# Sums of the softmax rows sent through the ring of the maxima, with four PSUM banks, and added up by VectorE

## The edit

The maxima's ring has four banks; the bank of the sums is gone. Turns of the ring are counted in a new table, in which each pair's sums take a turn behind the units of their step. TensorE no longer accumulates the sums over a chunk: each pair's product with ones starts afresh in its turn of the ring. VectorE copies the first pair of a chunk into the sums' SBUF buffer, and adds each further pair to it there. ScalarE's copy of the sums is gone, and GpSimd and the stores wait on the ring's counters.

```diff
--- before.py
+++ after.py
@@ -306,7 +306,7 @@
 CHUNK_END = [STEPS.index((c, (c + 1) * CH // P - 1)) + 1 for c in range(CPB)]
 ROWS = 3 * HD
 RING = 5
-SB, MB = 3, 3
+SB, MB = 3, 4
 TPC = CH // P
 ROWS_AFTER = 5
 LEAD = 20
@@ -385,10 +385,27 @@
     return range(FIRST[x], FIRST[x + 1]) if x < TOTAL else range(0)
 
 
+def turns():
+
+
+    turn, units, pairs = 0, [], {}
+    for x in range(-1, TOTAL + SUM_LAG):
+        for n in range(EARLY) if x < 0 else units_at(x):
+            units.append(turn)
+            turn += 1
+        if 0 < x - SUM_LAG + 1 < TOTAL and (x - SUM_LAG + 1) % 2 == 1:
+            pairs[x - SUM_LAG + 1] = turn
+            turn += 1
+    return units, pairs
+
+
 def step_of_rows(p, c):
 
     n = UNITS.index((p, ("rows", c)))
     return next((x for x in range(TOTAL) if FIRST[x] <= n < FIRST[x + 1]), -1)
+
+
+UNIT_TURN, SUMS_TURN = turns()
 
 
 def place(x):
@@ -445,7 +462,6 @@
         wo_in = probs[:, 0:4, :, :].rearrange("p r h c -> p (r h c)").rearrange("p (k d) -> p k d", k=KT)
         ps_s = ctx.enter_context(nc.psum_tensor("ps_s", [P, SB, CH], F32))
         ps_o = ctx.enter_context(nc.psum_tensor("ps_o", [P, CH], F32))
-        ps_l = ctx.enter_context(nc.psum_tensor("ps_l", [P, CH], F32))
         ps_m = ctx.enter_context(nc.psum_tensor("ps_m", [P, MB, CH], F32))
 
         causal_ready = sem("causal_ready")
@@ -458,9 +474,7 @@
         masked = sem("masked")
         pv_done = sem("pv_done")
         added = sem("added")
-        summed = sem("summed")
         o_copied = sem("o_copied")
-        l_copied = sem("l_copied")
         o_stored = [sem(f"o_stored{i}") for i in range(2)]
         l_stored = [sem(f"l_stored{i}") for i in range(2)]
         m_ready = sem("m_ready")
@@ -505,7 +519,7 @@
 
             def load_rows(p, c):
 
-                sp.wait_ge(m_used, UNITS.index((p, ("rows", c))) + 1 + MB)
+                sp.wait_ge(m_used, UNIT_TURN[UNITS.index((p, ("rows", c)))] + 1 + MB)
                 for half in range(2):
                     sp.dma_start(q_st[ROWS + half:ROWS + half + 1, c, :, :].rearrange("a h (t q) -> a (h t) q", q=P).bitcast(F32),
                                  max_rows[:, half, :].bitcast(F32)).then_inc(rows_loaded, DMA)
@@ -522,7 +536,7 @@
                 p, c, _, _ = place(x)
                 b, g = divmod(p, KV)
                 n = p * CPB + c
-                sp.wait_ge(l_copied, n + 1)
+                sp.wait_ge(m_used, SUMS_TURN[x] + 1 + MB)
                 sp.dma_start(att_l[b, g * GRP:(g + 1) * GRP, c * CH:(c + 1) * CH], l_sb[0:P:HD, n % 2, :]).then_inc(l_stored[n % 2], DMA)
 
             sp.dma_start(wo_rows[:, :], perm).then_inc(wo_index_in, DMA)
@@ -586,20 +600,11 @@
                     act.wait_ge(o_stored[n % 2], n // 2 * DMA)
                 act.activation(o_sb[:, n % 2, :], ps_o[:, :], ACT.Copy).then_inc(o_copied, 1)
 
-            def copy_l(x):
-                n = x // NSTEP * CPB + place(x)[1]
-                act.wait_ge(summed, x // 2 + 1)
-                if n >= 2:
-                    act.wait_ge(l_stored[n % 2], n // 2 * DMA)
-                act.activation(l_sb[:, n % 2, :], ps_l[:, :], ACT.Copy).then_inc(l_copied, 1)
-
             for x in range(TOTAL + SUM_LAG):
                 if x < TOTAL:
                     exps(x)
                 if ends_chunk(x - LAG):
                     copy_o(x - LAG)
-                if ends_chunk(x - SUM_LAG + 1):
-                    copy_l(x - SUM_LAG + 1)
 
         @block.gpsimd
         def _(pool):
@@ -630,7 +635,7 @@
                 if kt * P >= c * CH:
                     pool.wait_ge(masked, diagonals_to(x))
                 if x >= 5:
-                    pool.wait_ge(summed, x // 2 - 1)
+                    pool.wait_ge(m_ready, SUMS_TURN[x - 4] + 1)
                 if first < off:
                     pool.tensor_copy(pairs[:, x // 2 % 2, :, first:off], probs[:, (x - 1) % RING, :, first:off])
                 for i in range(2):
@@ -654,21 +659,22 @@
             def unit(n):
 
                 p, (j, t, g) = UNITS[n]
-                bank = n % MB
+                turn = UNIT_TURN[n]
+                bank = turn % MB
                 w = min(CH, (t + 1) * P - g * CH)
                 if g == t * P // CH:
-                    wait_apart(dve, m_ready, n + 1, dve_passed)
+                    wait_apart(dve, m_ready, turn + 1, dve_passed)
                     dve.tensor_tensor_reduce(scratch[:, bank, 0:w], ps_m[:, bank, 0:w], causal[:, CH - w:CH], 1.0, LOWEST,
                                              ALU.add, ALU.max, part_max[:, j, t, g:g + 1]).then_inc(m_used, 1)
                 else:
-                    dve.wait_ge(m_ready, n + 1)
+                    dve.wait_ge(m_ready, turn + 1)
                     dve.tensor_reduce(part_max[:, j, t, g:g + 1], ps_m[:, bank, 0:w], AX.X, ALU.max).then_inc(m_used, 1)
                 if (j, t, g) == (GRP - 1, (c := t // TPC) * TPC + TPC - 1, c):
                     finish(p, c, n)
 
             def finish(p, c, n):
 
-                dve.wait_ge(m_used, n + 1 + MB)
+                dve.wait_ge(m_used, UNIT_TURN[n] + 1 + MB)
                 dve.tensor_reduce(neg_max[:, :, :], part_max[:, :, c * TPC:(c + 1) * TPC, :], AX.X, ALU.max, negate=True).then_inc(max_found, 1)
 
             def rows(n):
@@ -676,11 +682,26 @@
                 before = p * CPB + c
                 if before:
                     dve.wait_ge(rows_loaded, ROW_LOADS * DMA * before)
-                dve.wait_ge(m_ready, n + 1)
-                turned = ps_m[0:GRP * TPC, n % MB, 0:P]
+                dve.wait_ge(m_ready, UNIT_TURN[n] + 1)
+                turned = ps_m[0:GRP * TPC, UNIT_TURN[n] % MB, 0:P]
                 dve.tensor_copy(max_rows[:, 0, :], turned).then_inc(max_cut, 1)
                 dve.wait_ge(max_cut, before + 1)
                 dve.tensor_tensor(max_rows[:, 1, :], turned, max_rows[:, 0, :].bitcast(F32), ALU.subtract).then_inc(m_used, 1)
+
+            def sums_of(x):
+
+                p, c, kt, _ = place(x)
+                off = place(x - 1)[3]
+                n, turn = p * CPB + c, SUMS_TURN[x]
+                total = l_sb[:, n % 2, off:CH]
+                dve.wait_ge(m_ready, turn + 1)
+                if kt == 1:
+                    if n >= 2:
+                        dve.wait_ge(l_stored[n % 2], n // 2 * DMA)
+                    dve.tensor_copy(total, ps_m[:, turn % MB, off:CH]).then_inc(m_used, 1)
+                else:
+                    dve.wait_ge(m_used, SUMS_TURN[x - 2] + 1 + MB)
+                    dve.tensor_tensor(total, ps_m[:, turn % MB, off:CH], total, ALU.add).then_inc(m_used, 1)
 
             def maxima(ns):
                 for n in ns:
@@ -692,8 +713,10 @@
                 dve.wait_ge(wo_hi_done, i + 1)
                 dve.tensor_tensor(wo_lo[:, k, m:m + CH], ps_s[:, i % SB, :], wo_hi[:, k, m:m + CH].bitcast(F32),
                                   ALU.subtract).then_inc(wo_split, 1)
-            for x in range(TOTAL):
+            for x in range(TOTAL + SUM_LAG):
                 maxima(units_at(x))
+                if x - SUM_LAG + 1 in SUMS_TURN:
+                    sums_of(x - SUM_LAG + 1)
                 if x == TOTAL - LEAD + 4:
                     dve.wait_ge(sums_in, DMA)
                     invert(dve, sums[:, :], parts, inverted)
@@ -702,8 +725,8 @@
         def _(pe):
             def unit(n):
                 p, one = UNITS[n]
-                bank = n % MB
-                pe.wait_ge(m_used, n + 1)
+                bank = UNIT_TURN[n] % MB
+                pe.wait_ge(m_used, UNIT_TURN[n] + 1)
                 if one[0] == "rows":
                     pe.wait_ge(max_found, p * CPB + one[1] + 1)
                     pe.transpose(ps_m[0:GRP * TPC, bank, 0:P], neg_max[:, :, :].rearrange("p j t -> p (j t)"),
@@ -742,15 +765,13 @@
                 ins.then_inc(pv_done, 1)
 
             def pair_sums(x):
-                p, c, kt, _ = place(x)
-                off = place(x - 1)[3]
-                if kt == 1 and x > 1:
-                    pe.wait_ge(l_copied, p * CPB + c)
+                off, turn = place(x - 1)[3], SUMS_TURN[x]
+                pe.wait_ge(m_used, turn + 1)
                 pe.wait_ge(added, 2 * (x // 2 + 1))
                 for j in range(GRP):
-                    ins = pe.matmul(ps_l[j * HD:(j + 1) * HD, off:CH], ones[:, :], pairs[:, x // 2 % 2, j, off:CH],
-                                    start=(kt == 1), stop=ends_chunk(x), skip_group_check=True)
-                ins.then_inc(summed, 1)
+                    ins = pe.matmul(ps_m[j * HD:(j + 1) * HD, turn % MB, off:CH], ones[:, :], pairs[:, x // 2 % 2, j, off:CH],
+                                    start=True, stop=True, skip_group_check=True)
+                ins.then_inc(m_ready, 1)
 
             pe.wait_ge(ident_in, DMA)
             pe.wait_ge(ones_ready, 1)
@@ -777,7 +798,7 @@
                     done = upto
                 if 0 <= x - LAG < TOTAL:
                     values(x - LAG)
```

(2 more changed lines are left out.)

## The computation

```python
q = apply_rope(q, 0); k = apply_rope(k, 0)
k = jnp.repeat(k, GROUP, axis=1)          # GROUP = 4
v = jnp.repeat(v, GROUP, axis=1)
scores = jnp.einsum('bhqd,bhkd->bhqk', q, k) / math.sqrt(HEAD_DIM)
scores = jnp.where(causal[None, None, :, :], scores, jnp.float32(-1e+20))
attn = jax.nn.softmax(scores, axis=-1)
out = jnp.einsum('bhqk,bhkd->bhqd', attn, v)
```

## Where the time went without the edit

| what | value |
|---|---|
| median of three runs | 3489.07 us |
| profiled execution, its own time / its span | 3486.45 us / 3484.7 us |
| mean granted TensorE clock | 0.975 |
| TensorE busy, whole span | 3322.1 us (95%) |
| stretch 1500 to 1700 us (attention), of 200 us: TensorE / VectorE / ScalarE / GpSimd busy | 199.16 / 138.22 / 119.80 / 137.67 us, clock 1.00 |
| stretch 700 to 900 us, of 200 us: the same | 198.81 / 137.76 / 118.05 / 137.07 us, clock 1.00 |
| L751, matmuls of the sums, 320 pairs | 2560 instructions, 306.9 us busy |
| L579, exponentials | 2560, mean 542 ns |

### Its profile

One profiled execution on the slowest core, in us unless ns is written; L12 is line 12 of the kernel. 1 busy time (PEld: TensorE's weight loads), 2 busy tenths in 40 slices (PEclk: granted clock), 3 DMA queues, 4 the chain that ended last, 5 costly groups with the idle time before them and its releaser, 6 DMA issues. The chain is left out here.

```text
span 3484.7 us, 50518 instructions
## 1 busy us (share of the span) xinstructions
PE 3322.1 (95%) x18618; PEld 1952.8 (56%) x18618; DVE 2092.6 (60%) x4451; ACT 1644.0 (47%) x3086; POOL 2090.0 (60%) x1463
## 2 busy tenths in 40 slices
PE   6999997999999999999999999999999799996995
PEld 5888885545445545545545545545544488882442
DVE  3223224766666666666666666666665256653885
ACT  2111110556556656656656656556556321214873
POOL 2444443466767767667667667666667645541775
PEclk9999997899999999999999999999999899998997
DMA  4443445111101101101101101101100334323231
GB/s 152 130 148 111 128 119 157 38 32 44 50 25 51 50 23 53 50 23 53 50 23 53 50 23 53 50 21 56 50 18 31 119 103 150 125 98 145 97 121 73
DMA packets 157782, 256.60 MB, mean 74 GB/s; under 512 B 45824, under 2 KB 54272, under 8 KB 155744
## 3 DMA queue, kind: packets, MB, share of 16 engines
q1 hardware_dynamic: 145888, 215.61, 20.2%
q0 software_dynamic: 11648, 37.76, 3.3%
HBM read 153.70 MB, written 98.57 MB: 72 GB/s over the span
## 5 line engine op out<-in xcount | busy, mean ns | idle before, releaser
L579 ACT ACTIVATE probs<-ps_s 128x512 f32<-128x512 f32 (+3 forms) x2560 | 1204.9, 542 | 775.9 <-PE ps_s L729 705.6
L638 POOL TENSOR_TENSOR pairs<-probs 128x1024 f32<-128x1024 f32 (+2 forms) x640 | 1228.7, 1940 | 478.2 <-ACT probs L579 478.2
L665 DVE TENSOR_REDUCE part_max<-ps_m 128x1 f32<-128x512 f32 x1536 | 1000.8, 684 | 374.4 <-PE ps_m L719 374.1
L729 PE MATMUL ps_s<-q_st,k_st 98*128 98x512 f32 (+3 forms) x2560 | 984.7, 397 | 7.6 <-ACT probs L579 6.1
L719 PE MATMUL ps_m<-k_st,q_st 96*128 96x512 f32 (+3 forms) x2560 | 955.0, 395 | 32.5 <-DMA ident<-identity 21.7
L729 PEld LDWEIGHTS ps_s<-q_st,k_st 98*128 98x128 f32 x2560 | 480.9, 189 | 548.3 <-ACT probs L579 260.7
L661 DVE CUSTOM_DVE_ANT_0 scratch<-ps_m,causal 128x128 f32<-128x128 f32 (+3 forms) x1024 | 485.9, 484 | 259.6 <-PE ps_m L719 256.8
L719 PEld LDWEIGHTS ps_m<-k_st,q_st 96*128 96x128 f32 x2560 | 489.6, 192 | 231.8 <-DVE part_max L665 95.5
L740 PE MATMUL ps_o<-probs,v_st 128*32 128x512 f32 (+3 forms) x5120 | 600.9, 541 | 0.5 <-POOL probs L622 0.5
L751 PE MATMUL ps_l<-pairs,ones 128*32 128x512 f32 (+1 forms) x2560 | 306.9, 551 | 0.9 <-POOL pairs L638 0.9
L251 DVE SCALAR_TENSOR_TENSOR prod<-ps_qk,bqk,trig 128x512 f32<-128x512 f32 x160 | 109.0, 744 | 294.9 <-POOL halves L217 161.7
(11 more groups left out here) (97 smaller groups left out, 3318.8 us busy)
## 6 DMA issues: line engine op xcount, KB each, us to landing
qk_halves<-halves SPq DMA_DIRECT2D x160, 256.0 KB
q_st<-qk_halves SPq DMA_DIRECT2D x64, 512.0 KB, 4.8
x_in<-x_chunks SPq DMA_DIRECT2D x8, 2048.0 KB, 11.6
q_st<-qk_halves SPq DMA_DIRECT2D x64, 256.0 KB, 3.5
att_o<-o_sb SPq DMA_DIRECT2D x64, 256.0 KB, 2.4
x<-z SPq DMA_DIRECT2D x32, 512.0 KB, 5.6
x<-x SPq DMA_DIRECT2D x32, 512.0 KB, 6.9
att<-att_o SPq DMA_DIRECT2D x7, 2048.0 KB, 8.4
```

The source lines that it names most:

```text
L579: act.activation(probs[:, x % RING, j, off:CH], ps_s[:, n % SB, off:CH], ACT.Exp, scale=HD ** -0.5).then_inc(exp_done, 1)
L638: pool.tensor_tensor(pairs[:, x // 2 % 2, heads, off:CH], probs[:, (x - 1) % RING, heads, off:CH], probs[:, x % RING, heads, off:CH], ALU. ...
L665: dve.tensor_reduce(part_max[:, j, t, g:g + 1], ps_m[:, bank, 0:w], AX.X, ALU.max).then_inc(m_used, 1)
L729: pe.matmul(ps_s[:, n % SB, off:CH], k_st[0:ROWS + 2, p % 2, kt * P:(kt + 1) * P], q_st[0:ROWS + 2, c, j, off:CH], start=True, stop=True). ...
```

## On the chip

The kernel now needs 2.5% less time.

The changed kernel takes 3399.58 us, the median of four runs (3398.17 to 3400.66), against 3487.72 us for the kernel before on the same chips: a ratio of 0.9747, 95% interval 0.9735 to 0.9759.

What follows compares the result with a forecast made beforehand. The prediction took TensorE to bound attention, with weight loads held by VectorE. Its sum was 3489 - 38 for waits removed + 5 for waits that remain, about 3456 us, range 3425 to 3490 us.

Steps and rivals of the forecast that it cites:

- TensorE sets the pace: In attention TensorE was taken to bound the kernel: busy 199.16 of 200 us, against 138.22 for VectorE.
- its busy time hides holds: TensorE's busy time in attention includes weight loads of the maxima's matmuls waiting 497 times, 147.2 us, for VectorE.
- the fourth bank would remove most waits: In the maxima's ring, a slack of one reduction, about 0.68 us, exceeds a typical wait of 0.30 us.
- the price of one wait: Attention's weight loads: 0.14 us lost per wait, 70 us for 497 waits; half taken, 35 to 40 us.
- that very case: A 256-column matmul followed by the next after 0.12 us, or 0.26 us where the load waited 0.24 us.
- The halving: Half of the 70 us for attention's waits was taken, as longer matmuls cover more: 35 to 40 us.
- the forecast's own 497 waits: Weight loads of the maxima's matmuls in attention waiting for VectorE to free a bank, 147.2 us together.
- The 5 us that the sum set aside: Allowance of 5 us for waits that remain in attention's steps with five units.
- VectorE's additions would be harmless: VectorE's 320 copies or additions, 220 us, fall where it waits for TensorE; it gets about 80% busy.
- the delay of 0.4 us: VectorE's additions delay the next step's first unit by some 0.4 us, less than the 0.68 us slack.
- The strongest way to the other side: VectorE's bursts and slowed GpSimd additions lengthen load waits, 0.1 us in 320 pairs: about 3520 us; chance of slower 0.09.
- ScalarE's copies were off the path: Leaving out ScalarE's 64 copies of the sums gains nothing on the path.

## Afterwards

### Why the prediction had the right cause and too small a size

The change gives the ring of the row maxima a fourth PSUM bank, and pays for it by sending the softmax sums through the same ring, with VectorE adding them up. It made the kernel 88 us faster (ratio 0.9747, 0.9735 to 0.9759), where 33 us were forecast (3456 us, with a range of 3425 to 3490 us). The account below prices the work between the first and the last score of attention, which became 87.1 us shorter; the rest of the kernel changed by about 1 us.

**Main cause: TensorE's weight loads no longer wait for VectorE to free a bank.** The fourth bank alone, with the sums kept out of the ring and ScalarE's copies in place, took 3401.9 us, the same gain as the whole change. The move of the sums alone, with three banks, took 3485.2 us against 3489.4 us for the kernel before on that chip. And with three banks and nothing moved, reductions that read half the columns took 3406.8 us. So the gain comes when the bank is free earlier, by one more bank or by a shorter reduction, and not otherwise.

**That TensorE sets the pace, and that its busy time hides holds, was right.** From 1500 to 1700 us it was "busy" 199.16 us before and 199.91 after, for 1231 and 1292 matmul records. Over the whole kernel its busy time fell by 80 us with the same 18618 matmuls. What was held is named only at the weight loads.

**That the fourth bank would remove most waits was right.** From the first score to the last they fell from 513 (154.4 us) to 109 (25.7 us).

**The step that failed is the price of one wait.** The prediction read 0.14 us lost for a load that had waited 0.24 us, from the start of the matmul ahead of the held one to the start of the held one, and then took half of it as an estimate, 0.07 us for each of 497 waits, 35 to 40 us in all, 38 in its sum. Both halves of that step were wrong:

- The interval was cut off too early. A held unit loses time behind it as well: in that very case the next matmuls came 0.42 us after it, where 0.33 us follow a unit that was not held. The hold cost 0.23 us, nearly all of the wait. Normally the weights load while the matmul ahead runs: where a 512-column unit between two scores was free, its load began 232 ns ahead of its matmul, and where it was held, 2 ns ahead. So the load itself comes onto the path. The Trainium skill, page "TensorE: Matmul & The Clock Gate", section "Step-by-step: what each phase is for", says that TensorE pulls weight loads ahead of running matmuls, so that the next tile's weights load meanwhile, while the matmuls keep their order. The trace agrees, with the 232 ns.
- The halving had no row behind it; without it the sum would have come to 3424 us, still 24 us too slow. Held 512-column units cost 178 ns between two 512-column scores and 130 ns ahead of the values with a 512-column score in front; with a 256-column score in front they cost 246 ns. From the first score to the last, 87.1 us were won for 404 waits fewer, 0.22 us each: three times the 0.07 us, and about two thirds of the 128.7 us by which the waits fell. At that price the forecast's own 497 waits would have been about 107 us, of which some eight in ten go away.

The 5 us that the sum set aside for waits that remain were too few as well: halving the reductions of the changed kernel took the 109 that remained to 17 and the loop from 2002.2 to 1990.1 us, 12.1 us less.

**That VectorE's additions would be harmless was right.** They were put at 220 us and came to 191 with the copies; an addition took 625 ns, and VectorE had idled 155.6 us in front of the 256 of them. Cut to one column they changed the time by 1.4 us, within the spread. They fall where TensorE has just done the values and the sums of a pair, about two microseconds without a unit (L772 is the matmul of the sums, L704 VectorE's addition, L742 a unit, L671 its reduction):

```profile
1503.95 0.13 PEld L772 LDWEIGHTS ps_m<-pairs,ones 128*32 128x32 f32 x4 [0.30 <-DVE part_max L671]
...
1504.38 1.04 PE L772 MATMUL ps_m<-pairs,ones 128*32 128x512 f32 x8
...
1505.49 0.69 DVE L704 TENSOR_TENSOR l_sb<-ps_m,l_sb 128x512 f32<-128x512 f32 x1 [0.34 <-PE ps_m L772]
...
1505.69 0.40 PE L742 MATMUL ps_m<-k_st,q_st 96*128 96x512 f32 x1
...
1506.12 0.69 DVE L671 TENSOR_REDUCE part_max<-ps_m 128x1 f32<-128x512 f32 x1
```

In this timeline of the changed kernel the sum is taken out while the next step's first unit is only coming: that unit's matmul ended at 1506.09 and its reduction started at 1506.12, so that of the delay of 0.4 us that the forecast allowed for, next to nothing is seen here. The 0.30 us that the load of the sums waited for VectorE cost nothing either. In the kernel before, that load stood idle for the same 0.30 us with no releaser named, and the median time from the first matmul of the values to the first of the sums, of 512 columns, is 883 ns in both kernels.

**The strongest way to the other side did not come.** It was that the additions would come in bursts that VectorE can't absorb, and would slow GpSimd. GpSimd's pair additions took 1944 ns after and 1940 before. Even with three banks, where the additions leave the least room, the units waited no longer with them than without (134.6 us in the two largest groups of waits, against 134.8). An expectation written before that run had it at 3500 us or more; it measured 3485.2. This much more work for VectorE cost nothing here, where it lies in the gap between the bursts of units.

**That ScalarE's copies were off the path was right.** ScalarE had waited 50 us in front of them, but the kernel that kept them, with four banks, was as fast.

On the bank itself: the Trainium skill, page "PSUM — Partial Sum Buffer", section "PSUM bank collisions raise a hardware error", asks that accesses of two engines to one bank be ordered by a semaphore, as a read by VectorE and a write by TensorE that meet there raise an error, while different banks run clean together. The kernel keeps that order with the ring's counters, and no run here lets the two meet in one bank. That three banks next to each other cost nothing by themselves is shown by time: with halved reductions the three-bank kernel took 3406.8 us, and units that were not held, between two 512-column scores, came at the same spacing with three banks as with four (266 + 236 ns against 264 + 240).

Halving the reductions of the changed kernel won 28 us more: 12.1 us from the first score to the last, for 92 waits (21 us) fewer, and 16.8 us ahead of the first score. There VectorE was busy 29.93 of the 30 us from 600 to 630 us in the changed kernel, so that its reductions set the pace. The granted clock from 552 to 700 us was also higher, 0.88 against 0.77; how much of the 16.8 us is the clock's stays open.

### What to carry to other kernels

When TensorE is "busy" all the time in a stretch with a ring of PSUM banks, look at the waits of its weight loads and price a wait over both neighbours: from the start of the matmul ahead to the start of the one behind, against the same kinds of neighbours without a wait. Ring depth is worth most of the wait that it spares (here 87 us for 129 us of waits), and a bank that only accumulates can be given to the ring when another engine has a gap at the point where the partial sums come out. Look for that gap in the timeline, not in the engine's busy share.

### What the runs showed of the hardware

- A weight load that waits for a semaphore cost more than the delay ahead of its matmul shows: 178 ns on average for 512-column matmuls between two scores, of which 75 ns stood ahead of the held matmul (341 against 266) and 103 ns behind it (339 against 236).
- The busy time of TensorE contained these holds: with the same 18618 matmuls it fell from 3322 to 3242 us.
- With three banks the waits of the units did not change when VectorE's load rose from 138 to 156 us of 200; they changed with the number of banks and with the length of a reduction.
- An idle stretch in front of a weight load need not be a hold: those of the sums' loads were 134 us in the kernel before, and the matmuls behind them came no sooner or later (883 ns) when the profile put a part of them down to VectorE.
